# An adaLN block kernel on eight cores: another order at the start, and softmax denominators added up in four short parts a head

## What was changed

In the prologue ScalarE evaluates silu ahead of the first square root. PE begins with 13 warming products that stand ahead of everything. The weight product `absorb_q` no longer reads a threefold copy that ScalarE made (`thrice` is gone): it writes 32 rows three times instead, and stands behind the first two transposes. The rope columns of `wq` and their low parts become stages of their own, `k_two` moves from ScalarE to GpSimd, and `mla_qk` is loaded ahead of `x_rest`. In the attention seven heads are summed in four parts of two key tiles: four adds on GpSimd and four products with ones a head, where there were six and two. The partial sums lie in a ring of four slots, and an add waits for the product that read its slot. All positions in `AT` and all banks are new; the diff shows only a few of them.

```diff
@@ -51,7 +51,10 @@
...
-SUMS = [(range(0, REST), range(REST, KT))] * (H - 1) + [(range(0, 2), range(2, 4), *(range(t, t + 1) for t in range(4, KT)))]
+SUMS = [tuple(range(t, t + 2) for t in range(0, KT, 2))] * (H - 1) + [(range(0, 2), range(2, 4), *(range(t, t + 1) for t in range(4, KT)))]
+SLOTS = 4
+ADDS = [(u, n) for u in range(H) for n, part in enumerate(SUMS[u]) if len(part) > 1]
+SLOT = {which: i % SLOTS for i, which in enumerate(ADDS)}
...
@@ -153,184 +156,184 @@
...
-    silu=(6.50,),
...
-    thrice=(8.50,),
-    absorb_q=(9.39,),
...
-    root=(5.50, 9.24),
...
-    down_q=(13.53, 14.02),
...
-    turn1=(7.70, 8.40, 12.89),
...
-    sums=(45.69, 48.82, 57.59, 60.40, 63.61, 63.90, 75.32, 75.61, 86.59, 86.88, 94.28, 95.15, 100.70, 102.15, 103.60, 103.92, 104.21, 104.50,
...
+    silu=(7.43,),
...
+    wq_rope=(14.49,),
...
+    absorb_q=(12.69,),
...
+    root=(9.21, 13.06),
...
+    down_q=(14.59, 16.18),
...
+    turn1=(11.69, 12.38, 15.54),
...
+    sums=(48.52, 48.77, 49.02, 49.27, 52.45, 54.76, 55.01, 58.87, 63.37, 63.62, 63.87, 64.12, 74.18, 74.43, 74.68, 74.93, 84.50, 84.75,
...
-    turn1=(1, 2, 4),
+    turn1=(1, 2, 5),
...
-    down_q=(5, 6),
+    down_q=(4, 6),
...
@@ -445,13 +448,13 @@
...
-        sums = inside(third, 0, 2 * 2, NQ).rearrange("p (n i) q -> p n i q", n=2)
+        sums = inside(third, 0, SLOTS, NQ)
...
@@ -556,6 +561,15 @@
...
+        def sums_read(eng, i):
...
+            if i >= 0:
+                u, n = ADDS[i]
+                if n + 1 == len(SUMS[u]):
+                    use["values_of", u].wait_full(eng)
+                else:
+                    eng.wait_ge(summed, SUMMED[u, n])
...
@@ -567,11 +581,12 @@
...
+            pe.wait_ge(ones_set, 1)
+            keep_warm(pe, g, banks[0].data, 13)
...
-                pe.wait_ge(ones_set, 1)
-                keep_warm(pe, g, bank.data, 8)
...
@@ -582,7 +597,7 @@
...
-                    keep_warm(pe, g, bank.data, 6)
+                    keep_warm(pe, g, bank.data, 4)
...
@@ -593,12 +608,14 @@
             def absorb_q():
...
-                pe.wait_ge(thrice, 1)
-                bank.wait_free(pe)
+                bank.wait_free(pe)
+                pe.wait_ge(early_in, 16)
+                keep_warm(pe, g, bank.data, 8)
+                pe.wait_ge(mla_qk_in, 16)
...
-                    pe.matmul(bank.data[0:SPLIT, h * DC:(h + 1) * DC], wuq3[:, h, :], wuk[:, h, :], start=True, stop=True)
-                for h in range(H):
-                    mm = pe.matmul(bank.data[0:DC, H * DC + h:H * DC + h + 1], wuk[:, h, :], wuq[:, h, DC:DC + 1], start=True, stop=True)
+                    for j in range(SPLIT // DC):
+                        pe.matmul(bank.data[j * DC:(j + 1) * DC, h * DC:(h + 1) * DC], wuq[:, h, 0:DC], wuk[:, h, :], start=True, stop=True)
+                    mm = pe.matmul(bank.data[SPLIT:P, h:h + 1], wuk[:, h, :], wuq[:, h, DC:DC + 1], start=True, stop=True)
...
@@ -659,6 +676,7 @@
...
+                    pe.wait_ge(k_two_done, 2)
...
@@ -687,12 +705,14 @@
...
-                of = sums[:, u % 2, n, :] if len(part) > 1 else probs[:, part[0], :]
+                of = sums[:, SLOT[u, n], :] if len(part) > 1 else probs[:, part[0], :]
...
+                else:
+                    mm.then_inc(summed, 1)
...
@@ -964,22 +984,20 @@
...
-            def repeat_weights():
-                act.wait_ge(mla_qk_in, 16)
-                act.activation(wuq3.rearrange("p h (n c) -> p h n c", c=DC), wuq[:, :, None, 0:DC].to_broadcast([P, H, SPLIT // DC, DC]),
-                               ACT.Identity).then_inc(thrice, 1)
+            def rope_weights():
+                act.wait_ge(rows_in, 32)
+                for c in (0, LAT):
+                    act.activation(g.bq[c + DC:c + LAT, :], bqr[c + DC:c + LAT, :], ACT.Identity, scale=QK_SCALE)
+                    act.activation(g.wq[:, :, c + DC:c + LAT], wqr, ACT.Identity, scale=QK_SCALE).then_inc(wq_rope_done, 1)
...
             def absorbed_q():
...
-                act.wait_ge(rows_in, 32)
...
-                                   ACT.Identity, scale=QK_SCALE)
-                    act.activation(g.wq[:, :, c + DC:c + LAT], wqr, ACT.Identity, scale=QK_SCALE)
+                                   ACT.Identity, scale=QK_SCALE).then_inc(wq_hi_done, 1)
...
-                    act.activation(g.bq[c + DC:c + LAT, :], bqr[c + DC:c + LAT, :], ACT.Identity, scale=QK_SCALE)
-                    bias = act.activation(g.bq[c:c + DC, :], bank.data[0:DC, H * DC:H * DC + H], ACT.Identity, scale=QK_SCALE)
+                    bias = act.activation(g.bq[c:c + DC, :], bank.data[SPLIT:P, 0:H], ACT.Identity, scale=QK_SCALE)
...
@@ -992,11 +1010,6 @@
...
-            def k_two(j):
-                bank = use["down_k", j]
-                bank.wait_full(act)
-                act.activation(g.k2[0:LAT, j * BANK:(j + 1) * BANK], bank.data[0:LAT, :], ACT.Identity, bias=ec("bkv")[0:LAT, :]).then_inc(bank.free, 1)
...
@@ -1199,14 +1212,20 @@
...
+            def rope_weights_low():
+                for n, c in enumerate((0, LAT)):
+                    dve.wait_ge(wq_rope_done, n + 1)
+                    low = g.wq[2 * DC:SPLIT, :, c + DC:c + LAT]
+                    dve.scalar_tensor_tensor(out=low, in0=wqr[2 * DC:SPLIT], scalar=QK_SCALE, in1=low, op0=ALU.mult, op1=ALU.subtract)
...
             def query_weights():
...
+                dve.wait_ge(wq_hi_done, 2)
...
-                    for at, full in ((c, bank.data[2 * DC:SPLIT, 0:H * DC].rearrange("p (h c) -> p h c", h=H)), (c + DC, wqr[2 * DC:SPLIT])):
-                        low = g.wq[2 * DC:SPLIT, :, at:at + DC]
-                        last = dve.scalar_tensor_tensor(out=low, in0=full, scalar=QK_SCALE, in1=low, op0=ALU.mult, op1=ALU.subtract)
+                    low = g.wq[2 * DC:SPLIT, :, c:c + DC]
+                    last = dve.scalar_tensor_tensor(out=low, in0=bank.data[2 * DC:SPLIT, 0:H * DC].rearrange("p (h c) -> p h c", h=H), scalar=QK_SCALE,
+                                                    in1=low, op0=ALU.mult, op1=ALU.subtract)
...
@@ -1471,6 +1490,12 @@
...
+            def k_two(j):
...
+                cols = slice(j * BANK, (j + 1) * BANK)
+                pool.wait_ge(k_hi_done, j + 1)
+                pool.tensor_copy(g.k2[0:LAT, cols], g.k1[0:LAT, cols]).then_inc(k_two_done, 1)
...
@@ -1507,13 +1532,15 @@
...
             def sum_up(u, n, k):
...
-                if u >= 2 and k == 0:
-                    use["values_of", u - 2].wait_full(pool)
-                for t in (part[k], part[k + 1]):
-                    exps_done(pool, u, t)
...
-                before = probs[:, part[0], :] if k == 0 else sums[:, u % 2, n, :]
-                pool.tensor_tensor(sums[:, u % 2, n, :], before, probs[:, part[k + 1], :], ALU.add).then_inc(sum_step, 1)
+                if k == 0:
+                    exps_done(pool, u, part[0])
+                    sums_read(pool, ADDS.index((u, n)) - SLOTS)
+                use["scores", u, part[k + 1] + (1 if part[k + 1] < REST else 2)].wait_read(pool)
+                if part[k] < REST <= part[k + 1]:
+                    use["scores", u, REST + 1].wait_read(pool)
+                before = probs[:, part[0], :] if k == 0 else sums[:, SLOT[u, n], :]
+                pool.tensor_tensor(sums[:, SLOT[u, n], :], before, probs[:, part[k + 1], :], ALU.add).then_inc(sum_step, 1)
...
@@ -1555,15 +1582,15 @@
...
+            sp.dma_start(mla_qk, g.d["mla_qk"]).then_inc(mla_qk_in, 16)
...
-            sp.dma_start(mla_qk, g.d["mla_qk"]).then_inc(mla_qk_in, 16)
...
```

More of the change, by code:

```diff
@@ L201 @@
[L201 to L207, removed]
@@ L232 @@
[L232 to L240, removed]
@@ L259 @@
-    kT_low=(124.96, 131.52, 139.78, 145.27, 161.75, 175.01, 186.80, 196.07, 203.93, 212.62),
-    qT_out=(124.34, 132.52, 139.13, 144.49, 162.34, 177.10, 186.31, 194.95, 200.75, 212.32),
-    kT_out=(125.46, 132.02, 142.47, 145.77, 162.05, 175.50, 187.30, 196.57, 206.05, 212.91),
-    maxima=(125.65, 132.26, 141.81, 148.00, 163.00, 176.42, 187.94, 197.21, 205.17, 213.91),
-    score=(126.24, 133.85, 144.49, 148.59, 166.06, 178.31, 188.53, 200.75, 208.53, 215.93),
-    oT=(136.44, 140.45, 156.06, 160.49, 172.10, 190.69, 196.72, 211.13, 215.43, 222.93),
@@ L265 @@
-    oT_out=(138.63, 141.11, 156.72, 161.25, 172.56, 191.34, 197.38, 213.21, 216.09, 223.38),
-    proj=(139.57, 142.45, 161.17, 162.06, 174.10, 192.23, 198.71, 214.55, 217.01, 224.09),
-    x_out=(142.98, 143.79, 162.28, 163.16, 175.20, 196.94, 199.84, 215.93, 218.11, 225.19),
-    move=(122.87, 124.87, 129.76, 142.62, 150.53, 176.65, 178.79, 189.93, 195.10, 211.99),
-    maximum=(126.46, 127.69, 133.41, 134.02, 143.18, 144.00, 149.56, 150.17, 164.53, 165.71, 177.23, 177.83, 188.74, 189.35, 198.02, 198.62,
-             206.61, 207.21, 214.71, 215.32),
@@ new lines @@
+    mod_cols=(7.74,),
+    mod_cols_out=(9.65,),
+    wq_rope=(14.49,),
+    wq_rope_low=(15.69,),
+    absorb_q=(12.69,),
+    wq_hi=(15.64,),
+    wq_low=(16.47,),
+    k_three=(19.21,),
+    silu_cb=(12.97,),
```

(189 more changed lines are left out.)

103 lines of the change are left out of this document (1 added, 102 removed), and 30 rows, old and new, of tables (exps, reduce, scores, values_of).

## The program it belongs to

```python
mod = (silu(c) @ wmod).reshape(4, 6, 1, -1)
sa, ca, ga, sb, cb, gb = ...
h = layernorm(x) * (1 + ca) + sa
# 8 heads, 1024 keys; q and k have 128 + 32 columns, made from 32-column latents
c_q, c_kv = h @ W_DQ + b_DQ, h @ W_DKV + b_DKV
q = concat(c_q @ W_UQ + b_UQ, c_q @ W_QR + b_QR)
k = concat(c_kv @ W_UK + b_UK, h @ W_KR + b_KR)
attn = softmax(q @ k.T / sqrt(160))
x = x + ga * ((attn @ v_c) @ W_O + b_O)
h = layernorm(x) * (1 + cb) + sb
x = x + gb * ffn(h)      # two layers: local attention, layernorm, a * gelu(g)
```

## The kernel as it stood

| | |
|---|---|
| median of 3 runs | 273.83 us (273.62 to 274.26) |
| the profiled execution | 274.94 us |
| span in the profile, slowest core | 273.2 us (cores 269.4 to 273.2) |
| PE busy | 241.8 us (89%) |
| DVE busy | 192.6 us (71%) |
| ACT busy | 154.4 us (57%) |
| POOL busy | 150.9 us (55%) |
| ACT exponentials, L1031 | 80 of 559 ns |
| DVE maxima, L1236 | 80 of 675 ns |
| POOL adds, L1516 | 44 of 1.42 us, 62.7 us in all |

### One profiled run, no edit

The page is one execution under the profiler, slowest core; times in us unless marked ns, Lnnn a source line. Parts: engine busy times, 40 slices in busy tenths (PEclk is TensorE's granted clock), DMA queues, the critical chain, the costliest instruction groups (busy, mean ns, idle before and its releaser), DMA issues.

```text
span 273.2 us, 7720 instructions; the slowest of 8 cores (269.4 to 273.2 us)
## 1 busy us (share of the span) xinstructions
PE 241.8 (89%) x2833; PEld 165.2 (60%) x2833; DVE 192.6 (71%) x469; ACT 154.4 (57%) x326; POOL 150.9 (55%) x163
## 2 busy tenths in 40 slices
PE   5099879989899999979599898999989998899993
PEld 5096645546455555548347666776676686567792
DVE  0443898999999996535698999376658898834331
ACT  0656525666675665640245775854386965692262
POOL 8100543868978899994466875452515467444010
PEclk9999998999999999999989999999999999999996
DMA  6898000000000000000003101000001022010000
GB/s 147 201 309 290 20 1 0 2 4 2 2 1 2 2 4 0 2 4 2 0 0 82 37 7 39 23 2 0 4 0 41 2 61 62 1 23 2 1 20 24
DMA packets 3902, 9.76 MB, mean 36 GB/s; under 512 B 647, under 2 KB 1451, under 8 KB 3610
## 3 DMA queue, kind: packets, MB, share of 16 engines
q1 hardware_dynamic: 3722, 8.94, 12.2%
q10 hardware_dynamic: 144, 0.33, 0.4%
HBM read 6.57 MB, written 0.30 MB: 25 GB/s over the span
## 4 chain that ended last, share of the span: by engine, by line
PE 48%; DVE 18%; POOL 8%; issue 7%; ACT 4%; DVEq 0%; POOLq 0%; ACTq 0%
PE bank L781 8%; POOL third L1516 8%; PE bank L857 4%; PE bank L667 4%; PE bank L910 3%; PE bank L668 3%; PE bank L679 3%; DVE max_part L1236 3%; PE bank L922 3%; PE bank L639 2%; PE bank L874 2%; DVE first L1365 2%; PE bank L832 2%; PE bank L791 2%; DVE local_neg_max L1391 1%
## 5 line engine op out<-in xcount | busy, mean ns | idle before, releaser
L1031 ACT ACTIVATE second<-bank 128x464 f32<-128x464 f32 x80 | 40.6, 559 | 27.1 <-PE bank L668 18.5
L1236 DVE TENSOR_REDUCE max_part<-bank 116x1 f32<-116x512 f32 x80 | 49.7, 675 | 1.8 <-PE bank L639 1.7
L1516 POOL TENSOR_TENSOR third<-third,second 128x580 f32<-128x580 f32 x28 | 39.8, 1421 | 5.2 <-POOL third L1516 3.6
L1532 POOL TENSOR_TENSOR first<-first 128x512 f32<-128x512 f32 (+1 forms) x20 | 25.3, 1271 | 18.2 <-DVE first L1365 18.2
L667 PE MATMUL bank<-q,k 128*128 128x464 f16 (+1 forms) x128 | 31.0, 293 | 1.6 <-DVE max_part L1236 0.8
L781 PE MATMUL bank<-ffn,rows_hT 128*128 128x512 f32 (+1 forms) x60 | 31.7, 638 | 0.7 <-DVE rows_hT L1350 0.5
L668 PE MATMUL bank<-q,k 128*128 128x464 f16 (+1 forms) x128 | 30.7, 292 | 0.0
L1516 POOL TENSOR_TENSOR third<-second 128x580 f32<-128x580 f32 x16 | 22.9, 1428 | 14.0 <-ACT second L1031 12.2
L1539 POOL TENSOR_TENSOR first<-first,local_rinv 128x512 f32<-128x512 f32 (+1 forms) x20 | 20.6, 1044 | 9.8 <-DVE local_rinv L1386 9.3
L1546 POOL TENSOR_TENSOR local_diag<-mask,local_neg_max 128x256 bf16<-128x256 bf16 (+1 forms) x20 | 12.1, 613 | 22.6 <-DVE local_neg_max L1391 22.6
L679 PE MATMUL bank<-second,val 128*32 128x145 f32 x512 | 20.4, 291 | 0.5 <-ACT second L1031 0.4
(11 more groups left out here) (191 smaller groups left out, 538.2 us busy)
## 6 DMA issues: line engine op xcount, KB each, us to landing
ffn<-in_ffn SPq DMA_DIRECT2D x2, 1668.0 KB, 18.7
v_cross<-v_own SPq DMA_DIRECT2D x18, 130.0 KB, 2.2
mla_vo<-in_mla_vo SPq DMA_DIRECT2D x1, 644.0 KB, 8.8
first<-in_rope SPq DMA_DIRECT2D x1, 640.0 KB, 19.8
early<-in_early ACTq DMA_DIRECT2D x1, 321.5 KB, 6.7
x<-in_x_own SPq DMA_DIRECT2D x1, 320.0 KB, 6.5
first<-in_mla_qk SPq DMA_DIRECT2D x1, 260.0 KB, 9.7
wmod<-in_wmod SPq DMA_DIRECT2D x1, 256.0 KB, 7.3
```

The costliest lines, as they stand in the source:

```text
L1031: act.activation(out, of, ACT.Exp).then_inc(bank.free, 1)
L1236: dve.tensor_reduce(max_part[0:T, u % 2, t, j:j + 1], bank.data[0:T, :], AX.X, ALU.max, negate=True).then_inc(bank.free, 1)
L1516: pool.tensor_tensor(sums[:, u % 2, n, :], before, probs[:, part[k + 1], :], ALU.add).then_inc(sum_step, 1)
L1532: pool.tensor_tensor(both, both, flat(rot_sin[0:t.w, t.two, i]), ALU.add).then_inc(added[i], 1)
```

## Forecast, written ahead of the run

The prediction took late silu, warming products and the weight product to bound the prologue, and GpSimd's adds to set the attention's end. It summed 273.8 - 3.5 (start) - 0.3 (attention) = 270.0 us, range 266.0 to 273.2 us.

## On the chip

The edit saved 4.4% of the run time.

The changed kernel took 261.9 us (median of 4 runs, 261.37 to 262.4), the kernel before 273.73 us in the same comparison: a ratio of 0.9564, 95% interval 0.9538 to 0.959. Executions in which the cores of one die run slower are left out of every comparison.

What follows compares the result with a forecast made beforehand.

Steps and rivals of the forecast that it cites:

- 3.5 us from the start: Prologue: the latents begin 3.5 us sooner, and the first maxima should move with them.
- 0.3 us net from the attention: Attention: fewer adds end waits of about 3 and 1.5 us; added products cost 4.2 us; 0.3 us gained.
- nothing from the local layers: Local layers: work kept, only order and banks new; no gain added, two us of spread either way.
- the transposes come 3 us sooner: Prologue: with silu first the root needs no table between its two steps; transposes start some 3 us sooner.
- the late warming products: Prologue: PE makes the warming products late; named among what bounds the start, with no size of its own.
- still ahead of the latents: Prologue: the weight product, 3.7 us long before, still precedes the latents and starts with the transposes.
- GpSimd's adds held the stage: Attention: its end is set by GpSimd's adds; taking away 14 of 44, 22 us, drops it off the path.
- the 14 new products would eat the gain: Attention: PE makes 14 more products with ones at 0.30 us each, 4.2 us on the limiting engine.
- TensorE has no room: Attention: PE is busy 24.7 of 25 us, so it has no room.
- The strongest way to the other side: Added products cost in full, new order eats the prologue's gain, local layers lose 2 us: 276 us; slower had chance 0.12.

## Afterwards

### Why the prediction was wrong

The forecast was 270.0 us, 3.8 us less than before: 3.5 us from the start, 0.3 us net from the attention, nothing from the local layers. Measured were 261.9 us, 11.9 us less. The main causes were named and have the right sign; the size of the first, and the sum of the second, were wrong. The main cause of the outcome is the start. Silu first as the only change brought the first maxima 6.7 us sooner and 3.4 us of time; with the small weight products and the four parts added it made 8.1 of the 11.9 us. The four parts as the only change made 2.1, which leaves about 6 us to the two edits of the start; no run had these two alone. The other 3.8 us come with the order drawn anew, the new banks, a shorter ring (four slots for the seven of these trials) and the stages that moved, and no run parts these.

**The start was said to give 3.5 us; it gave 7.7 us on the slowest core.** The forecast let the transposes come 3 us sooner, by the table load that the root no longer needs, although it had named the late warming products. But the rows to transpose were made from 12.6 us on, and the transposes began at 17.15: they stood on TensorE behind twelve warming instructions, and these behind silu, which stood behind the root on ScalarE. With silu moved alone they began at 10.2 instead of 15.9 us, mean of the cores, 5.7 us sooner, and the latents 6.3 us, where 3.5 had been said. The step that failed is this one term: it followed the data of the transposes, not the engine that was to make them.

Of the table loads the trace before has four by 14.8 us, 1.28 us each, and the trace after two, the first at 1.15 us, ahead of any data. The Trainium skill, "ScalarE: Activation LUTs", section "Table sets: the hidden batching unit", says that a logarithm followed by an exponential needs one load, as one set has both. After, the set is loaded by hand and the trace agrees: nothing stands between 9.18 and 9.71 us but the two functions. Before, a second load of 1.28 us stood between them (10.44 us), so the rule didn't hold for the loads placed automatically.

**The weight product was called still ahead of the latents, and its 3.7 us were not taken off.** It became 0.7 us on the slowest core: 64 instructions, each with 32 columns of weights, lie side by side where 32 wider and narrower ones followed each other. Made alone, this edit brought the latents 2.9 us sooner and 1.8 us of time; with silu first and the four parts there, it still took 2.5 us off the time, though the first maxima came only 0.3 us sooner; where the rest of the 2.5 arose stays open. The Trainium skill, "TensorEngine Tiling (Array Packing)", section "Theoretical Speedup", gives up to four times for a dimension of at most 32. The trace agrees in kind, but the 3.7 and 0.7 us of the two slowest cores mix two rates of TensorE: between cores of these two profiles at the slower rate the product went from 3.65 to 1.08 us, a factor of 3.4, at the quicker from 2.09 to 0.74, a factor of 2.8. This term was left out of the sum, though the diff showed it.

**The attention was said to gain 0.3 us; it gained 4.0 us in the mean of the cores and 3.1 on the slowest.** That GpSimd's adds held the stage was right: with the four parts as the only change TensorE's idle time in it fell from 6.9 to 3.2 us. That the 14 new products would eat the gain was right in part: the busy time rose by 2.6 us (in the changed kernel by 1.8), where 4.2 had been reckoned at 0.30 us each, and 1.2 us were left in the stage, 2.1 us in the time. What the sum lacked is the idle time that another order takes back. With the three edits in the old order and the old banks TensorE still stood still 3.3 us of 92.0; in the changed kernel 1.2 us of 89.5, and on every core it was busy 59.95 of the 60 us between 45 and 105 us. A sum over the changed operations sees nothing of this. The step that failed here is that TensorE has no room: this was read from 25 us in which TensorE was busy 24.7, and over the whole stage it had 6.9 us of room. How much of those 2.5 us each moved stage or bank gives wasn't tried.

**The local layers were given nothing; they gained 1.0 us** in the mean, 2.0 on the slowest core. GpSimd's work in them fell from 69.0 to 66.4 us; 1.9 us of this is the last scaling of the rope factors, which began at 124.1 us before, at the end of the attention, and at 107.2 us after, inside it. VectorE's fell from 102.4 to 100.2 with the same 266 instructions. Whether either is what shortens these layers was not tried.

**The strongest way to the other side, 276 us, did not come.** The added products did cost time, but the new order fed TensorE better instead of worse.

### What to carry to other kernels

Before pricing a start, list for its first product what stands ahead of it in its own engine's order and what each of those waits for. Here one activation of 0.2 us behind another engine's data held back twelve warming instructions, and moving it was worth 3.4 us, against 2.1 and 1.8 for the two other edits tried alone. Read the room of the busiest engine over the whole stage and not from its fullest stretch: here it was idle 6.9 of 93.5 us. With the instructions unchanged, that idle time is the most that a new order can give in the stage; take it as a term of the sum, beside those of the operations added and removed. A gain seen on the mean core may reach the time only in part, when the cores move apart: look at the slowest core against the mean.
